# Moving the gather of block rows and the first expert load in the last attention batch

### What is the reference?

```python
x = x + xattn(layernorm(x), ctx_1024, ...)           # x: (8, 512, 512)
f = layernorm(x)
q, k, v = split(f @ W_qkv + b_qkv)                   # 16 heads of 32
attn_out = softmax(q @ k.T / sqrt(32)) @ v
gate = softmax(f @ W_gate + b_gate)
top_g, top_i = top_k(gate, 2)
combine = sum(one_hot(top_i, 8) * top_g[..., None], axis=2)
expert_out = einsum('bsd,edf->bsef', f, W_experts) + b_experts
x = x + attn_out + einsum('bsef,bse->bsf', expert_out, combine)
```

### Which lines change?

On the queue of SyncE, in the last batch, the stacks of slots 0 and 3 in the list of calls, `stacks(b, 1, 0, (0, 3), ...)`, are issued ahead of `load_expert(0)` and no longer behind it. On GpSimd the eight gathers `fetch(8)` to `fetch(15)` no longer stand right behind `fetch(0)` to `fetch(7)`: four stand behind `weigh(0)`, four behind `weigh(1)`. Their number, sizes and targets stay.

```diff
                 sp.dma_start(V, Vst).then_inc(q["f_v_in"], 16)
                 if last:
                     read_list()
+                stacks(b, 1, 0, (0, 3), number(b, "R1")[0] + 1)
+                if last:
                     load_expert(0)
-                stacks(b, 1, 0, (0, 3), number(b, "R1")[0] + 1)
                 if not last:
...
             for i in range(U):
                 fetch(i)
-            for i in range(U):
-                fetch(U + i)
             for i in range(3):
                 weigh(i)
+                for j in range(4 * i, min(4 * i + 4, U)):
+                    fetch(U + j)
             attended(B - 1, 0)
             weigh(3)
```

### Where does the old version spend its time?

How to read it: one execution, slowest core, us unless ns; L and a number is a source line. 1 busy time by engine, 2 the same in 40 slices (tenths; PEclk the granted TensorE clock), 3 DMA queues, 4 the chain that set the end, 5 groups by cost and what they waited for, 6 DMA issues and landing times.

```text
span 1361.0 us, 27015 instructions
## 1 busy us (share of the span) xinstructions
PE 1252.1 (92%) x7540; PEld 961.7 (71%) x7541; DVE 960.1 (71%) x2149; ACT 893.8 (66%) x1874; POOL 373.4 (27%) x580
## 2 busy tenths in 40 slices
PE   5928999999888899999999999999996999999997
PEld 4927888888666567767777677777774666787775
DVE  5517888888678888888888888888885673433332
ACT  3303444444348789999999999999995783334332
POOL 0002222222200011310213102130005174667775
PEclk9878999999899999999999999999999898999999
DMA  5055777777665247455674555744559677887874
GB/s 185 14 171 176 277 259 252 267 261 254 237 171 137 60 135 171 86 126 140 159 170 85 125 138 153 179 83 127 134 122 251 243 188 185 242 190 131 143 139 59
DMA packets 114301, 225.28 MB, mean 166 GB/s; under 512 B 27627, under 2 KB 35963, under 8 KB 111941
## 3 DMA queue, kind: packets, MB, share of 16 engines
q1 hardware_dynamic: 86517, 181.76, 44.4%
q0 software_dynamic: 26624, 42.04, 17.2%
q10 hardware_dynamic: 1104, 0.81, 0.2%
HBM read 89.72 MB, written 77.75 MB: 123 GB/s over the span
## 4 chain that ended last, share of the span: by engine, by line
PE 72%; DVE 7%; DMA 7%; ACT 5%; issue 4%; SPq 3%; another core or an unknown queue 1%; POOL 1%; POOLq 1%; DVEq 0%; ACTq 0%
PE banks L237 14%; PE banks L239 13%; PE banks L238 13%; PE banks L1241 8%; PE banks L1222 8%; PE banks L1200 7%; DMA out_dram<-plain,score_bias 4%; ACT plain L928 2%; ACT banks L921 2%; DVE plain L1761 2%; SPq L417 2%; PE banks L1330 1%; PE banks L1070 1%; PE banks L1108 1%
## 5 line engine op out<-in xcount | busy, mean ns | idle before, releaser
L237 PE MATMUL banks<-parts 128*128 128x512 f32 (+8 forms) x1036 | 418.4, 404 | 29.7 <-DVE parts L1542 7.4
L239 PE MATMUL banks<-parts 128*128 128x512 f32 (+8 forms) x1036 | 398.4, 385 | 0.0
L238 PE MATMUL banks<-parts 128*128 128x512 f32 (+8 forms) x1036 | 397.9, 384 | 0.0
L1761 DVE TENSOR_REDUCE plain<-banks 128x1 f32<-128x512 f32 x512 | 339.9, 687 | 72.8 <-PE banks L1200 54.8
L921 ACT ACTIVATE banks<-banks,plain 128x512 f32<-128x512 f32 x512 | 345.1, 679 | 15.5 <-DVE plain L1761 15.2
L928 ACT ACTIVATE plain<-banks 128x1024 f32<-128x1024 f32 x256 | 265.8, 1038 | 45.7 <-PE banks L1222 40.4
L237 PEld LDWEIGHTS banks<-parts 128*128 128x128 f32 (+2 forms) x1036 | 198.9, 192 | 79.0 <-issue 18.3
L239 PEld LDWEIGHTS banks<-parts 128*128 128x128 f32 (+2 forms) x1036 | 197.6, 191 | 39.1
L238 PEld LDWEIGHTS banks<-parts 128*128 128x128 f32 (+2 forms) x1036 | 199.0, 192 | 28.6
L1200 PE MATMUL banks<-parts 96*128 96x512 f32 x512 | 181.2, 405 | 0.2 <-issue 0.2
L1222 PE MATMUL banks<-parts 104*128 104x512 f32 x512 | 176.0, 425 | 2.6 <-ACT plain L928 2.6
(11 more groups left out here) (193 smaller groups left out, 1532.0 us busy)
## 6 DMA issues: line engine op xcount, KB each, us to landing
parts<-parts SPq DMA_DIRECT2D x385, 128.0 KB, 2.4
parts<-h_turned SPq DMA_DIRECT2D x46, 512.0 KB, 6.2
experts_split<-parts SPq DMA_DIRECT2D x32, 512.0 KB, 4.1
h_turned<-parts SPq DMA_DIRECT2D x32, 512.0 KB, 2.9
parts<-experts_split SPq DMA_DIRECT2D x8, 2048.0 KB, 9.1
plain<-in_x_dram SPq DMA_DIRECT2D x32, 256.0 KB, 4.1
plain<-in_L_ffn_W_experts_dram SPq DMA_DIRECT2D x32, 256.0 KB, 4.2
out_dram<-plain SPq DMA_DIRECT2D x32, 256.0 KB, 2.8
```

The lines of the kernel that those rows point to most:

```text
L237: pe.matmul(out, stat[0], mov[0], start=first, stop=False)
L238: pe.matmul(out, stat[0], mov[1], start=False, stop=False)
L239: return pe.matmul(out, stat[1], mov[0], start=False, stop=last)
L1761: dve.tensor_reduce(nmx[:, k, t:t + 1], bank[SB[t]][:], AX.X, ALU.max, negate=True).then_inc(q["f_max"], 1)
```

### How fast was the old version?

| what | value |
|---|---|
| time, median of 3 runs | 1365.55 us (1362.95 to 1366.89) |
| profiled execution, its own time | 1362.68 us |
| profiled execution, span of the records | 1361.0 us |
| TensorE (PE) busy | 1252.1 us, 92% |
| VectorE (DVE) busy | 960.1 us, 71% |
| ScalarE (ACT) busy | 893.8 us, 66% |
| GpSimd (POOL) busy | 373.4 us, 27% |
| mean granted TensorE clock | 0.968 of full speed |
| TensorE busy in the slice from 1020.75 to 1054.8 us, in tenths | 6; 9 in the slices around it |

### What was predicted before the run?

In the last batch's early steps an unnamed wait, not TensorE, was taken to bound the kernel. Winning 8.11 us of wait and 3.8 us of clock, less 5 us charged, gave about 7 us: 1358.7 us, between 1351 and 1366.

### Did it help?

Change in run time: -0.48%.

The changed kernel takes 1355.63 us (median of 20 runs, 1349.47 to 1360.39) and the kernel before 1362.57 us in 20 runs on the same chip: a ratio of 0.9952, with a 95% interval of 0.9941 to 0.9963. The profiled execution spans 1355.8 us against 1361.0.

A forecast was written before the change was run, and what follows sets the result against it.

The forecast's parts named there:

- an unnamed wait that belongs to the second row of gathers: Early steps of the last batch: 8.11 us from 1045.66, ending 1.3 us after the gathers of blocks 8 to 15.
- Nothing waits for the moved rows: Rows of blocks 8 to 15 are first used behind the last batch, some 70 us later, so moving them delays nothing.
- Issuing the first stacks ahead of the first expert is neutral: Last batch: the first expert's 2 MB is still in place before its first early product, at about 1058 before.
- The wait of 8.11 us goes: Early last batch: moving the second eight gathers into idle GpSimd time removes the wait from 1045.66, winning 8.11 us.
- the clock behind it comes back, 3.8 us: Ten microseconds behind the long wait: granted clock recovers from 0.54, estimated as 8.19 x (1 - 0.54) = 3.8 us.
- a charge of 5 us: Moved gathers, beside loads of experts 1 and 2, can hold engines again; charged from the first eight's 2.03 and 3.23 us.
- A batch that ends earlier passes through to the end: Behind the last batch: the blocks keep TensorE busy, so the batch's gain should reach the end, about 7 us.
- the 11.9 us that were to be won: Last batch: gain before the 5 us charge, from the 8.11 us wait and the 3.8 us of clock.
- The way to a slower kernel: Each four-gather burst brings a wait like the old: 16.2 against 11.9 us won, giving 1369.9 us; chance of slower 0.11.

### Why was the prediction right, and which of its terms missed?

The main cause of the gain: eight indirect gathers in a row on GpSimd hold up ScalarE, VectorE and, behind them, TensorE. Moving the second eight behind two of GpSimd's weighings, in two rows of four, takes a wait of 8.11 us out of the chain. With this half of the change alone the kernel took 0.9939 of its time (0.9926 to 0.9952), against 0.9952 (0.9941 to 0.9963) for the whole change; the intervals overlap. An unnamed wait, below, is one that the chain puts down to "another core or an unknown queue".

- *The kernel is bound there by an unnamed wait that belongs to the second row of gathers.* Right. In the changed kernel the wait is gone, and TensorE is busy for 7.66 of the 8 us from 1046 in which it had 3.63. With the eight gathers late, but still in one row, a wait of 3.59 us came back at the row's new place, 26 us later in the span, and the kernel took 0.9982 (0.9966 to 0.9998).
- *Nothing waits for the moved rows, which are first used behind the batch.* Right in effect: the moved gathers add no wait to the chain.
- *Issuing the first stacks ahead of the first expert is neutral, as the expert is in place before its first product at about 1058.* Neutral it is: with that alone the kernel took 1.0006 of its time (0.9991 to 1.0021). The time was misread: before, the first product with the expert starts at 1047.83, and its second half at 1058.83. In the changed kernel the expert lands at 1046.39, 4.3 us ahead of its first product (1050.72). With the first eight gathers parted too, the earlier products come sooner, and TensorE waits 1.4 us for the expert.
- *The wait of 8.11 us goes, and the clock behind it comes back, 3.8 us.* The wait went, and the clock of the ten microseconds from 1054 is 1.00 where it was 0.54. The 3.8 us are not shown as a separate amount: the changed kernel still has 0.83 from 1030 to 1040 and 0.79 from 1046 to 1054, and over the 60 us from 1026 its clock is 0.94, against 0.89 before.
- *The moved gathers, in two rows of four, hold the engines again: a charge of 5 us.* This step missed. Its size was taken from the first row of eight, in which two waits of 2.03 and 3.23 us stand, as if the cost went with the gathers wherever they stand. Neither row of four has an unnamed wait, so the charge should have been nothing. How many stand in one row counts, as the one late row of eight shows; so does the place, as eight in a row brought 8.11 us at the old place and 3.59 us at the late one. With the first eight parted as well (three, then three, four, four and two behind weighings) the last unnamed waits left the chain, and the kernel took 0.9915 (0.9899 to 0.9931), with the clock at 1.00 from 1026 to 1086 us. But the three that stay at the start of the batch still hold ScalarE for 2.0 us, off the chain.
- *A batch that ends earlier passes through to the end.* In part. In the two profiled executions the last batch is 9.23 us shorter, but the span is only 5.2 us shorter: 1.53 us were lost ahead of the batch, where the kernels are the same, and 2.50 us behind it. In seven profiled executions of this kernel and its variants the part behind the batch took 228.15 to 234.06 us, with no clear trend with the batch's length: the kernel before has the shortest, the one with the gathers moved alone the longest, in an execution that was the slowest of its six runs. From one execution each, what was given back there can't be told from scatter.

So the gain came out at the size forecast, 6.9 us (1362.57 to 1355.63 us), by luck: the charge of 5 us was not due, and the 11.9 us that were to be won without it did not come in full either. In the profiled pair the last batch is 9.23 us shorter, and 4.03 us of that were lost again ahead of it and behind it. The absolute number, 1358.7 us, leaned on the first three runs of before, whose median was 1365.55 us.

The way to a slower kernel, each row of four bringing a wait as long as the old one, did not occur: these rows of four bring none.

What stays open is how a row of gathers holds the others. It isn't the bytes that they move: with 512 bytes a row in place of 2,048, VectorE still waited 7.07 us and ScalarE 6.59 us, and the kernel took 1.0013 (0.9996 to 1.0030). It isn't busy DMA engines alone: in the changed kernel they are fully busy (share 1.02) from 1064 to 1074, beside the second row of four, and TensorE works there for 9.54 of 10 us. That leaves GpSimd's issuing of the gathers, or their number of rows, together with what else runs at the place. The Trainium skill says on its page "DMA: Bandwidth & Descriptors", section "SWDGE vs HWDGE vs iDMA", that such a transfer's descriptors are computed by GpSimd in software and appended to rings in on-chip memory; the trace agrees so far that one gather of 128 rows takes GpSimd 1.01 us with either row length.

The waiting engine is not what is late. In the kernel before, the trace's semaphore records have five raises of TensorE at 1053.77 to 1053.96, up to 6.7 us behind the records of the products that they belong to, and ScalarE and VectorE start 0.02 us behind the raises that they wait for. With the eight gathers late in one row, six such raises stand together at 1074.70 to 1075.04, up to 3.0 us behind their products. Whether TensorE's work itself ended late (the ends of its records are modelled), or its raises did, or their delivery, no run here shows.

### What carries over to other kernels?

Part long rows of indirect DMAs on GpSimd: rows of four behind a piece of work that GpSimd does anyway brought no wait here, where eight in a row cost up to 8.1 us and a stretch at a low clock behind it. The place counts as well: a row of only three at the start of the batch still held ScalarE for 2.0 us, and rows of four at the old place were not run. Read a wait that the chain can't name against the timeline of an engine that seems to have no part in it; what gave it away was that two engines went on at once, just behind the last gather. When a chain no longer shows a wait, look at the engine's own timeline too: the chain may have gone another way. When a cost is carried over to moved work, ask whether it goes by the amount or by how the amount is bunched.

### What did the runs show of the hardware that was not expected?

- Rows of eight gathers of 128 rows each (1.0 us of GpSimd and a gap of 0.3 us each, so 10.2 to 10.4 us a row) hold engines that wait for TensorE's semaphores. The last wait in a row ended 0.5 to 1.3 us behind the row's last gather: 0.5 and 1.3 us in the kernel before, 1.1 in the changed one, 1.3 with the late row, 1.0 with quarter rows. Rows of four, of the same gathers with the same gaps but behind weighings, brought no such wait; a row of three at the start of the batch brought one of 2.0 us to ScalarE.
- The wait's length varies: the first row of eight, with nothing of it changed, shows unnamed waits of 5.26 us in all on the chain before, 5.97 after, 6.84 with the loads moved alone, and 1.04 with the gathers moved alone, where ScalarE waits another 2.0 us off the chain.
- TensorE's raises come late and together: five in 0.19 us at the end of the wait of 8.11 us, up to 6.7 us behind the records of their products.
- The gathers' bytes did not set it: a quarter of them left it, and with all rows parted the same 60 us moved 280 GB/s (268 before) at the full clock.
